# Head attention: the parts of the negated row maxima made by ScalarE and GpSimd, slot loads issued ahead of the maxima

**Profile.** How to read it: one execution, slowest core, us unless ns; L and a number is a source line. 1 busy time by engine, 2 the same in 40 slices (tenths; PEclk the granted TensorE clock), 3 DMA queues, 4 the chain that set the end, 5 groups by cost and what they waited for, 6 DMA issues and landing times. The chain is left out here.

```text
span 1184.0 us, 22130 instructions
## 1 busy us (share of the span) xinstructions
PE 924.2 (78%) x6977; PEld 572.7 (48%) x6977; DVE 939.5 (79%) x3713; ACT 743.7 (63%) x1197; POOL 327.5 (28%) x508
## 2 busy tenths in 40 slices
PE   6799984798887999754468898887777765788886
PEld 3357752133333677311247676662222223676775
DVE  3768896876652788686899999747999869999983
ACT  4477866054456788543667776756677566777672
POOL 2210005000001000024433344305565564434530
PEclk9999997598999999976869999998999986999999
DMA  8002224431200112100000000000000000000000
GB/s 222 5 1 55 90 71 75 113 56 36 48 3 1 37 54 90 36 0 1 1 2 2 2 2 2 1 1 1 1 1 0 1 1 1 7 7 10 8 6 10
DMA packets 36475, 31.41 MB, mean 27 GB/s; under 512 B 3763, under 2 KB 29148, under 8 KB 36364
## 3 DMA queue, kind: packets, MB, share of 16 engines
q1 hardware_dynamic: 33192, 27.44, 9.5%
q10 hardware_dynamic: 3172, 2.62, 0.8%
HBM read 25.56 MB, written 4.29 MB: 25 GB/s over the span
## 5 line engine op out<-in xcount | busy, mean ns | idle before, releaser
L1843 PEld LDWEIGHTS psum<-paired,onehot 128*64 128x64 f16 x2048 | 119.8, 208 | 33.5 <-DVE onehot L2267 22.5
L1843 PE MATMUL psum<-paired,onehot 128*64 128x64 f16 x2048 | 123.1, 288 | 15.1 <-ACT paired L1985 9.3
L1010 ACT ACTIVATE P<-psum 128x1024 f32<-128x1024 f32 x64 | 65.6, 1024 | 95.9 <-PE psum L1057 95.9
L1160 DVE TENSOR_REDUCE m<-psum 128x2 f32<-128x512 f32 x128 | 82.0, 685 | 25.1 <-PE psum L1036 22.0
L683 ACT ACTIVATE h<-psum,smallT 128x512 f32<-128x512 f32 x128 | 84.6, 688 | 17.9 <-DVE hl L800 9.1
L1454 POOL TENSOR_TENSOR Bu<-Bs,dtu 128x512 f32<-128x512 f32 x64 | 80.8, 1271 | 50.2 <-ACT Bs L1576 37.0
L800 DVE TENSOR_TENSOR hl<-h,hh 128x512 fp32r<-128x512 f32 x128 | 82.8, 688 | 14.7 <-PE psum L137 7.5
L691 ACT ACTIVATE hh<-h 128x512 fp32r<-128x512 f32 x128 | 76.0, 628 | 28.7 <-DVE h L796 28.7
L2129 POOL TENSOR_TENSOR WG<-WG,G 128x512 f32<-128x512 f32 x56 | 70.4, 1279 | 73.3 <-DVE expert L2251 70.8
L2189 DVE FIND_INDEX8 topi<-tops,sims 128x8 uint32<-128x32 f32 x512 | 83.0, 183 | 0.0
L1673 DVE TENSOR_TENSOR_SCAN h<-psum,Bu 128x512 f32<-128x512 f32 x64 | 77.8, 1216 | 6.0 <-ACT psum L1582 3.7
(11 more groups left out here) (319 smaller groups left out, 2282.7 us busy)
## 6 DMA issues: line engine op xcount, KB each, us to landing
everywhere<-gate_weights SPq DMA_DIRECT2D x48, 256.0 KB, 3.1
slots<-attention_parts SPq DMA_DIRECT2D x32, 96.0 KB
attention_parts<-parts ACTq DMA_DIRECT2D x18, 128.0 KB, 4.7
slots<-attention_parts SPq DMA_DIRECT2D x32, 64.0 KB
xin<-in_L_attn_a_x_dram SPq DMA_DIRECT2D x4, 256.0 KB, 4.7
w<-in_L_ffn_w_dram SPq DMA_DIRECT2D x1, 1024.0 KB, 5.4
key_out<-in_L_ffn_key_out_dram SPq DMA_DIRECT2D x2, 512.0 KB
slots<-attention_parts SPq DMA_DIRECT2D x32, 32.0 KB
```

The source lines that it names most:

```text
L1160: e.tensor_reduce(m[:, g // 8, h:h + 2], k.bank[g % 2].rearrange("p (a t) -> p a t", a=2), AX.X, ALU.max)\
L1843: mm = e.matmul(k.psum[h * LOW:(h + 1) * LOW, O0 + 2 * q + i // 8, i % 8 * 4 * HI:(i % 8 + 1) * 4 * HI], onehot[:, a, :, n], paired[:, :, ...
```

**Starting point.**

- median of 3 runs: 1194.21 us (1190.06 to 1197.38)
- profiled execution: 1185.82 us, span 1184.0 us
- busy of the span: PE 924.2 (78%), DVE 939.5 (79%), ACT 743.7 (63%), POOL 327.5 (28%)
- `turn_max` of the eight batches: first at 218.2 us, last at 343.0 us
- ACT `both`, 128x512: 591 ns
- POOL TENSOR_TENSOR, 128x512 f32 (another stage): 1271 ns
- SyncE's issue of one slot load (12 DMAs), of one batch's maxima (6 DMAs): 5.17 us, 4.05 us

**Reference program.**

```python
HEADS, HD = 16, 8                       # 8 batches, T = 256, width 128
x = inputs.reshape(B, T, NUM_HEADS, HEAD_DIM).transpose(0, 2, 1, 3)
q = x * rotation_params[None, :, None, :]
k = x * entangle_params[None, :, None, :]
v = x
attn_scores = jnp.einsum('bhid,bhjd->bhij', q, k) * scale
attn_weights = jax.nn.softmax(attn_scores, axis=-1)
out = jnp.einsum('bhij,bhjd->bhid', attn_weights, v)
```

**Change tried.** The five VectorE instructions after `turn_max` go. ScalarE reads bank 7 twice, once into `negm` and once into the first bf16 part; for batch b+1 it does so in step b, ahead of the third exponential. GpSimd makes the remainder and the other two parts. `turn_both` and `turn_out` come one group later on TensorE, and the matching `normalise` and `add` two maxima later on VectorE. SyncE issues a step's slot load before its maxima.

```diff
@@ sync @@
                 load(3)
                 for c in range(2, NC):
                     e.wait_ge(parts_kept[c], 16 * 2 * PARTS)
-                for b in range(B - AHEAD):
-                    if b + SLOTS <= B and b:
+                for b in range(1, B - AHEAD + 1):
+                    if b + SLOTS <= B:
                         e.wait_ge(s2_ready, b * G2)
                         load(b + SLOTS - 1)
-                    maxima(b + AHEAD)
+                    maxima(b + AHEAD - 1)
 
             @block.gpsimd
             def _(e):
@@ gpsimd @@
                             e.tensor_copy(Vh[:, u, j, :, :].rearrange("p (c s) x -> p s c x", s=2)[:, s, :, s * HC:(s + 1) * HC],
                                           V[:, bass.ds(2 * b + j, 1), :, :].rearrange("p a (c s) d -> p s (a c) d", s=2)[:, s, :, :])\
                                 .then_inc(vh_ready, 1)
-                per_batch(e, step)
+
+                def max_low_parts(b):
+                    e.wait_ge(negm_ready, b + 1)
+                    e.wait_ge(mhigh_ready, b + 1)
+                    e.tensor_tensor(nrest[:, :], negm[:, :], mparts[:, b % 2, 0, :], ALU.subtract).then_inc(nrest_ready, 1)
+                    e.wait_ge(nrest_ready, b + 1)
+                    e.tensor_copy(mparts[:, b % 2, 1, :], nrest[:, :]).then_inc(mmid_ready, 1)
+                    e.wait_ge(mmid_ready, b + 1)
+                    e.tensor_tensor(mparts[:, b % 2, 2, :], nrest[:, :], mparts[:, b % 2, 1, :], ALU.subtract).then_inc(mparts_ready, 1)
+                    e.wait_ge(mparts_ready, b + 1)
+
+                for b in range(AHEAD):
+                    step(b, b % 2)
+                for b in range(AHEAD):
+                    max_low_parts(b)
+                for b in range(AHEAD, B):
+                    step(b, b % 2)
+                    max_low_parts(b)
 
             @block.scalar
             def _(e):
@@ scalar @@
                     e.activation(both[:, :, :], k.bank[6].rearrange("p (r t) -> p r t", r=2),
                                  ACT.Copy).then_inc(both_ready, 1)
 
+                def max_high_part(b):
+                    e.wait_ge(mt_ready, b + 1)
+                    wait(e, nrest_ready, b)
+                    e.activation(negm[:, :], k.bank[7][0:HEADS, 0:T], ACT.Copy, scale=-1.0).then_inc(negm_ready, 1)
+                    if b >= 2:
+                        e.wait_ge(max_loaded[(b - 2) % SLOTS], 16 * MAX_LOADS * ((b - 2) // SLOTS + 1))
+                    e.activation(mparts[:, b % 2, 0, :], k.bank[7][0:HEADS, 0:T], ACT.Copy, scale=-1.0).then_inc(mhigh_ready, 1)
+
+                for b in range(AHEAD):
+                    max_high_part(b)
+
                 def step(b, u):
                     for g in range(G2):
+                        if g == 2 and b and b + 1 < B:
+                            max_high_part(b + 1)
                         if g == 1 and not (isinstance(b, int) and b == 0):
                             both_out(b - 1)
                         wait(e, s2_ready, b * G2 + g + 1)
@@ tensor @@
 
                 def turn_max(b):
                     wait(e, max_ready, (b + 1) * G1)
+                    wait(e, mhigh_ready, b)
                     wait(e, x_done, b - AHEAD)
                     for s in range(2):
                         mm = e.transpose(k.bank[7][0:HEADS, s * 128:(s + 1) * 128], m[:, s, :], k.ident[:, :])
@@ -1076,7 +1108,7 @@
                 def turn_both(b):
 
                     wait(e, both_ready, b + 1)
-                    wait(e, mstep, min((b + AHEAD) * 5 + 1, B * 5))
+                    wait(e, mhigh_ready, min(b + AHEAD + 1, B))
                     wait(e, x_done, b)
                     for i in range(2):
                         for r in range(2):
@@ -1108,9 +1140,9 @@
                         if g:
                             values(b, u, g - 1)
                         if not (isinstance(b, int) and b == 0):
-                            if g == 2:
+                            if g == 3:
                                 turn_both(b - 1)
-                            if g == 4:
+                            if g == 5:
                                 turn_out(b - 1)
                     values(b, u, G2 - 1)
                     if ahead:
@@ vector @@
                                         k.bank[g % 2].rearrange("p (a t) -> p a t", a=2), AX.X, ALU.max)\
                             .then_inc(max_ready, 1)
                         between(g)
-                    e.wait_ge(mt_ready, b + 1)
-                    i = 5 * b
-                    e.tensor_scalar(negm[:, :], k.bank[7][0:HEADS, 0:T], -1.0, None, ALU.mult).then_inc(mstep, 1)
-                    e.wait_ge(mstep, i + 1)
-                    if b >= 2:
-                        e.wait_ge(max_loaded[(b - 2) % SLOTS], 16 * MAX_LOADS * ((b - 2) // SLOTS + 1))
-                    e.tensor_copy(mparts[:, u, 0, :], negm[:, :]).then_inc(mstep, 1)
-                    e.wait_ge(mstep, i + 2)
-                    e.tensor_tensor(nrest[:, :], negm[:, :], mparts[:, u, 0, :], ALU.subtract).then_inc(mstep, 1)
-                    e.wait_ge(mstep, i + 3)
-                    e.tensor_copy(mparts[:, u, 1, :], nrest[:, :]).then_inc(mstep, 1)
-                    e.wait_ge(mstep, i + 4)
-                    e.tensor_tensor(mparts[:, u, 2, :], nrest[:, :], mparts[:, u, 1, :], ALU.subtract).then_inc(mstep, 1)
-                    e.wait_ge(mstep, i + 5)
-                    e.sem_inc(mparts_ready, 1)
 
                 def normalise(b):
 
@@ -1193,9 +1210,9 @@
                                     ALU.add).then_inc(x_done, 1)
 
                 def out_in(b, g):
-                    if b >= 0 and g == 5:
+                    if b >= 0 and g == 7:
                         normalise(b)
-                    if b >= 0 and g == 10:
+                    if b >= 0 and g == 12:
                         add(b)
 
                 for b in range(AHEAD):
```

More of the change, by code:

```diff
@@ L858, in head_attention @@
         v_turned, v_ready, low_ones, high_ones, v_ones = sem("v_turned"), sem("v_ready"), sem("low_ones"), sem("high_ones"), sem("v_ones")
-        s1_ready, max_ready, mt_ready, mstep, mparts_ready = sem("s1_ready"), sem("max_ready"), sem("mt_ready"), sem("mstep"), sem("mparts_ready")
+        negm_ready, nrest_ready, mmid_ready = sem("negm_ready"), sem("nrest_ready"), sem("mmid_ready")
+        s1_ready, max_ready, mt_ready, mhigh_ready, mparts_ready = sem("s1_ready"), sem("max_ready"), sem("mt_ready"), sem("mhigh_ready"), sem("mparts_ready")
         s2_ready, p_ready, pv_group = sem("s2_ready"), sem("p_ready"), sem("pv_group")
```

**Outcome.** Faster: a run takes 1.4% less time than it did.

| | before | after |
|---|---|---|
| median | 1192.95 us (1190.06 to 1197.38, 4 runs) | 1174.68 us (1171.77 to 1180.44, 4 runs) |
| profiled execution, its span | 1185.82, 1184.0 us | 1176.70, 1174.9 us |
| `turn_max`, first to last | 218.2 to 343.0 us: 124.8 | 222.4 to 329.6 us: 107.2 |
| steps 2 to 5, one step | 18.78 us | 15.37 us |

The ratio of the times is 0.9856, with a 95% interval of 0.9807 to 0.9905: 1.4% faster, at 1174.68 us against the 1180 us forecast and inside the range of 1172 to 1190.

A forecast was written before the change was run, and what follows sets the result against it. TensorE sets the pace within a step but waits for VectorE at each step's end. Savings of 2 x 1.9 + 5 x 1.6 = 11.8 us, perhaps about 3 more from the clock, gave 1180 us, range 1172 to 1190.

The forecast's parts named there:

- The gap: At five step ends, TensorE's wait for VectorE's parts chain shrinks: maxima start 1.9 us sooner, 1.6 us kept each.
- The two ends ahead of the steps: At two ends before the steps, the maxima start as soon as first scores are there, 1.9 us sooner each.
- The clock: TensorE's granted clock, 0.83 in a stretch with a gap: about 3 us more back if some steps no longer fall.
- ScalarE and GpSimd take the work: New work mostly fits: ScalarE's two readings, 0.8 us, go into 1.30 us idle before its third exponential; GpSimd nearly free.
- The way it could have ended on the other side: Maxima behind the 5.17 us slot load arrive late: 2 us or more lost in six steps, about 1197 us; slower 0.06.

**Why the prediction was right, and which terms were off.**

The main cause of the 1.4% is that the chain of five VectorE instructions left the end of the step, where TensorE waited for it. TensorE's idle time in a step fell from 2.51 to 0.66 us, and with the shorter gap the clock no longer fell in four of the five steps that begin with such an end (steps 1 to 5): each of these four went from 18.78 to 15.37 us. With stand-ins, five VectorE instructions of the same sizes on data that nobody reads, put back at that place alone, the block, from its first turning of the maxima to the last, took 128.1 us (124.8 before, 107.2 after) and the kernel was as slow as the original (ratio 0.9998, 0.9954 to 1.0043). With the same instructions spread over the step the block took 108.1 us and the kernel stayed fast (1176.63 us, ratio 0.9864). So neither the relief of VectorE nor the move to other engines as such brought the time, but the place.

- **The gap.** I counted 1.6 us at each of five step ends, 8.0 us: 1.9 us that the maxima start sooner, less 0.3 for a later wait of TensorE for ScalarE's copy of the output. Measured are 1.85 us in four steps; in the fifth (step 1) 1.05 us came off in all, its clock still fell, and the sum is 4 x 1.85 + 1.05 = 8.5. The term held, but the 0.3 us did not: in the step of the timeline, the copy ended at 301.19 us and the first values matmul began at 301.29, so the copy cost at most 0.1 us.
- **The two ends ahead of the steps.** I counted 1.9 us each, 3.8. The stretch from the first turning of the maxima to step 1 became 2.9 us shorter. VectorE's break there was 2.84 us and is now 1.22, the wait for first scores, so 1.6 us is what each could give. That the two terms together come so near, 11.4 against 11.8 us, is partly luck: one was too low and the other too high.
- **The clock.** I allowed about 3 us, at 1.7 us of lost work for a fall, if the fall went in some of the steps. In steps 2 to 5 the granted clock went from 0.91 to 1.00, that is, it stayed at the higher of its two levels (2.4 GHz), and the same 138 matmuls took 1.56 us less: 6.2 us. This is the mis-sized term: the price of one fall was near, but the fall went in four steps of five. Together: 8.5 + 2.9 + 6.2 = 17.6 us, as the block became shorter, against 11.8 + 3 forecast.
- **ScalarE and GpSimd take the work.** ScalarE's two readings were estimated at 0.8 us together and took 0.36 us each; the third exponential waits for TensorE still, not for them.
- **The way it could have ended on the other side.** I feared that the maxima, issued behind the slot load, would come late. They did not: they are issued 5.6 us before the next step starts, and no wait of TensorE for them stands in the trace. I had read the new load order as a risk only, and that was wrong: it is a condition of the gain. The old order let the parts go first, which was harmless while they were ready at the start of a step. With the parts made in the middle of it, the slot load stands behind them: with the old order alone put back, TensorE waited up to 4.5 us for a slot, 11.2 us over five steps, the block took 122.8 us and the kernel 1191.64 us, no faster than the original (ratio 0.9982, 0.9951 to 1.0014).
- **The later output turns** I left out of the sum. Undone, they cost 0.31 us a step in one run (15.68 against 15.37).

What remains open: what decides whether a given gap lets the clock fall, and why the clock fell further with the chain put back (0.83) than in the original (0.91).

**What to carry to other kernels.**

Look for the small chain that one engine runs at the turn of a step while the pacing engine waits, and move it to where its result is not yet wanted; the saving is the gap and, where the gap brings a fall of TensorE's clock as here, that fall too. When a result moves to a later time, look at everything that is issued in order behind it: here the order in which SyncE issues its DMAs had to change in the same edit, or the whole gain went into a new wait.

**What the runs showed of the hardware.**

Small gaps cost more than their length here, through TensorE's clock. A wait of 2.3 to 2.4 us at each step's start went with a fall in every step (0.91 in the kernel before, 0.83 or 0.91 with the chain put back), and one of 1.5 us, with three stand-ins at the step's end, in two steps of five. Waits of 0.6, 0.7 and 1.2 us for a slot load, each followed by one of 0.46 us for VectorE, went with a fall (0.90 or 0.91) in the first step of three kernels: the changed one, the one with the stand-ins spread, and the one with the output turns at their earlier places. Yet with the old order of the loads a step that began with 1.89 us of waiting for a slot load kept 1.00. So in these runs the length of the gap alone does not decide. In the Trainium skill, the page "TensorE: Matmul & The Clock Gate", section "A second HAM failure mode: psum-queue depth-cycling", tells of a kernel whose TensorE idled briefly and often between groups of matmuls, and whose clock went back and forth between its two levels. The trace agrees: in the kernel before, slices of 2 us show the clock at 0.50, its lower level, after a step's gap and at 1.00 again later in the same step, and with a gap of 0.6 us steps 2 to 5 of the changed kernel stay at 1.00. Two such slices of step 1 before, as length, busy PE, PEld, DVE, ACT and POOL, granted clock, DMA share and GB/s:

```profile
253.27:255.27 2.00, 2.00 (x11) 0.55 (x8) 1.10 (x2) 1.02 (x1) 0.00 (x0) 0.50 0.04 10
...
257.27:259.27 2.00, 2.00 (x22) 1.07 (x20) 1.42 (x5) 0.90 (x2) 0.00 (x0) 1.00 0.72 156
```

GpSimd and VectorE were both slower where the stand-ins met GpSimd's copies at a step's start (timeline of the kernel with three stand-ins, then of the changed kernel):

```profile
264.45 1.13 POOL L949 COPY Vh<-V 128x72 f32<-128x72 f32 x4 [9.72 <-PE psum L1107]
...
264.66 0.49 DVE L1193 TENSOR_TENSOR drest<-dsrc 16x256 f32<-16x256 f32 x1 [1.44 <-PE psum L1080]
```

```profile
298.92 0.80 POOL L946 COPY Vh<-V 128x72 f32<-128x72 f32 x4 [9.69 <-PE psum L1104]
```

The four copies took 1.13 us instead of 0.80, and the VectorE instruction, which reads SBUF twice, 0.49 us; the same one took 0.40 us where it was spread over the step. In the Trainium skill, the page "SBUF — State Buffer", section "🔬 SBUF: two separate sides", says that the two share a pair of ports, and that of a VectorE instruction with two SBUF inputs and a GpSimd one that reads SBUF the first to start holds the pair for the whole instruction, while the other waits. These rows agree in that both took longer when they met, the four copies together by 0.33 us and the VectorE instruction by 0.09; the order of the holds cannot be read from them.
